# Four signals of TensorE's side pieces left out of a recurrent loop, and the last sum given to VectorE

## The chip, the cores and the metric

The kernel runs on one core of a Trainium2 chip, in float32. The metric is the device time of one execution in microseconds (us). Five engines have instruction streams of their own and meet only through semaphores: TensorE (PE in the profile, its weight loads PEld), VectorE (DVE), ScalarE (ACT), GpSimd (POOL) and SyncE (SP), which here issues the DMAs of the loop.

## The reference, cut to what matters

Two layers, one behind the other, each added to its input. The first is a gated state-space layer with a causal convolution of 16 taps, whose weights are `cond_1024`; the second a plain recurrent layer whose start is the same `cond_1024`.

```python
# x: (16, 256, 256) = batch, time, features; cond_1024: (16, 256)
conv = conv_b + sum(x_pad[:, k:k + L, :] * cond_1024[k] for k in range(16))
proj = conv @ Wp + bp
B_t, C_t = softplus(proj[..., :64]), tanh(proj[..., 64:])
u = x @ Ws + bs
state = decay * state + dt * B_t * u           # over time
x1 = x + (C_t * state) @ Wo + bo
h = tanh(h_prev @ Wh + x1 @ Wx + b)            # over time, 256 steps, one after the other
out = x1 + h
```

## The kernel before

**Tiling.** Features lie on the partitions in two halves (m or k = 0, 1 of 128). Time is cut into 16 blocks (n) of 16 steps (s), a block into two parts of 8 steps; i = 2n + part counts the 32 halves. The recurrence h of block n runs on TensorE and ScalarE, and in its shadow the first layer of later blocks is worked out: the convolution for blocks n + 3 and n + 2, projections for n + 2, the state scan and x1 for n + 1.

**A step.** TensorE's `step` (L450) multiplies the four quarters of `Wh` for one output half m and one input half k, four matmuls. For m = 0 it waits for `h_ready[0]`, runs k = 0, waits for `h_ready[1]`, runs k = 1 and signals `mm_ready[0]`; then m = 1 in the same way, which signals `mm_ready[1]`. ScalarE (`step`, L351) waits for `mm_ready[m]`, takes the tanh into `h` and signals `h_ready[m]`, twice a step. Both semaphores count up by one a step, so a value names a step of the whole run.

**The pieces.** While ScalarE takes the tanh, TensorE runs one piece of other work, the same in every block (loop at L514): behind s = 1 to 4 the convolution (`conv_group`, L400, one half k and one tap group g each), behind s = 5 to 7 and 13 to 15 `drive` (x1 @ Wx), behind s = 8 and 9 `outputs` (y @ Wo), behind s = 10 `inputs` (x @ Ws), behind s = 11 and 12 `project` (conv @ Wp); behind s = 0 none. Four of them signal with their last matmul: the second tap group of each half (`conv_summed[k]`, behind s = 2 and 4), the second output half (`output_ready`, behind s = 9) and the last projection (`z_ready`, behind s = 12).

**Who waits for these signals.** For `conv_summed`: VectorE's first tap on a block (`tap`, L680, from s = 8 on) and SyncE's `load_slots` (L166), since the slots hold one block. For `z_ready`: ScalarE's `absolutes` (L295, behind the tanh of s = 13), SyncE's `load_x_now` (L190) and VectorE's last tap on a block. For `output_ready`: VectorE's `residual` (L661: x1 = x + y @ Wo + bo), at s = 10 for the next block's first part and at s = 2 for the second, and `scan_out` (L651: y), which must not overwrite a y that is being read. Each engine's stream is written out by hand in the order of steps; an instruction that waits holds up all behind it on its engine. TensorE waits ahead of `drive` for `x1_ready` (s = 5 and 13) and, at the end of s = 7, for `y_ready`.

**The end.** GpSimd's `add_h` (L254) adds x1 and h of each half into one of four output buffers, when the half's last tanh is done, for m = 0 and then for m = 1; it signals `out_ready`, and SyncE's `store` (L196) sends the buffer off. The last half's `add_h` waits for the very last tanh.

Of the kernel before, what the change touches and what calls it, by code (L numbers as in the profile page):

```python
# [6 lines left out]
ALU = mybir.AluOpType  # L7
# [6 lines left out]
P = 128  # L14
B, T, D, N, TAPS = 16, 256, 256, 64, 16
Q = 32
W = 2 * Q
# [37 lines left out]
def build(nc, xb, xp, x4, x4_first, vec, Wps, Wo, Wxh, out):  # L55
    ctx = ExitStack()
    with ctx:  # L57
# [97 lines left out]


        @block.sync
        def _(sp):
# [7 lines left out]
            def load_slots(n):  # L166

                if n > 3:
                    sp.wait_ge(conv_summed[1], n)
                sp.dma_start(slots4[:, :, :, :, :].rearrange("p k c j n -> p (k c j n)"),  # L170
                             x4[n].rearrange("p k n -> p (k n)")).then_inc(slot_in, 16)
# [18 lines left out]
            def load_x_now(n):  # L190

                if n > 2:
                    sp.wait_ge(z_ready, n)
                sp.dma_start(x_now[:, :, :, :].rearrange("p k j n -> p (k j n)"), xb[n]).then_inc(x_now_in, 16)
# [18 lines left out]
            for n in range(BLOCKS):  # L213
                if n >= 1:
                    store(2 * n - 1)
                if n == 0:
                    sp.wait_ge(conv_summed[1], 4)
                    load_quarter(4, 0)
                elif n + 4 < BLOCKS:
                    load_slots(n + 4)  # L220
                if n + 4 == BLOCKS:
                    sp.wait_ge(conv_summed[1], BLOCKS)
                    sp.sem_inc(slot_in, 16 * 3)
                if n % 2 and (n + 5) // 2 < BLOCKS // 2:
                    load_x((n + 5) // 2)
                store(2 * n)
                if n == 0:
                    load_quarter(4, 1)
                    sp.wait_ge(output_ready, 2)
                    load_quarter(4, 2)  # L230
                if n + 3 < BLOCKS:
                    load_x_now(n + 3)
                if n == 0:
                    load_quarter(4, 3)
                    load_x(2)
                if n + 3 == BLOCKS:
                    sp.wait_ge(z_ready, BLOCKS)
                    sp.sem_inc(x_now_in, 16 * 2)
# [5 lines left out]
        @block.gpsimd  # L244
        def _(pool):
            pool.memset(ident[:, :], 0.0).then_inc(ident_ready, 1)
            for i, (shift, _) in enumerate(LOG1P):
                pool.memset(shifts[:, i:i + 1], shift).then_inc(shifts_ready, 1)
            for q in range(TILES):
                pool.wait_ge(ident_ready, q + 1)  # L250
                pool.affine_select(out=ident[:, :], in_=ident[:, :], compare_op=ALU.not_equal, fill=1.0,
                                   base=-q * Q, pattern=[[-1, Q]], channel_multiplier=1).then_inc(ident_ready, 1)

            def add_h(i):  # L254

                r, part = i % OUT_RING, i % 2
                if i >= OUT_RING:
                    pool.wait_ge(stored[r], 16 * (i // OUT_RING))
                for m in range(2):
                    pool.wait_ge(h_ready[m], 1 + 8 * (i + 1))  # L260
                    ins = pool.tensor_tensor(out_sb[:, r, m, :].rearrange("p (j t b) -> p j t b", j=2, t=8),  # L261
                                             x1[:, part, m, :].rearrange("p (j t b) -> p j t b", j=2, t=8),
                                             h[:, m, part * 8:part * 8 + 8, :].rearrange("p t (j b) -> p j t b", j=2), ALU.add)
                ins.then_inc(out_ready, 1)

            def carry(n):

                pool.wait_ge(tail_step, TAIL * (n + 1))
                pool.tensor_copy(state[:, :, 0], state[:, :, STEPS]).then_inc(carried, 1)  # L269

            carry(0)
            for n in range(BLOCKS):
                if n + 1 < BLOCKS:
                    carry(n + 1)
                add_h(2 * n)
                add_h(2 * n + 1)


        @block.scalar
        def _(act):  # L280
# [14 lines left out]
            def absolutes(n):  # L295
                act.wait_ge(z_ready, n + 1)
                if n == 0:
                    act.wait_ge(bp_ready, 1)
                else:
                    act.wait_ge(y_ready, 16 * n)  # L300
                nc.scalar.activation(z_abs[:, :], z_ps[:, 0:P], ACT.Abs, bias=bp2[:, 0:1]).then_inc(abs_ready, 1)  # L301
# [80 lines left out]
        def _(pe):  # L382
# [17 lines left out]
            def conv_group(to, src, k, g):  # L400

                first = CHUNK * (1 - g)
                for q in range(TILES):
                    last = nc.tensor.matmul(to[q * Q:(q + 1) * Q], diag[:, g, k * TILES + q, :],  # L404
                                            src[:, k, q, :, first:first + JCOLS],
                                            start=g == 0, stop=g == 1, skip_group_check=True)
                if g == 1:
                    last.then_inc(conv_summed[k], 1)

            def project(f, k, w=Q):  # L410

                for c in range(P // w):
# [4 lines left out]
                                            start=k == 0, stop=k == 1, skip_group_check=True)  # L417
                if f == 1 and k == 1:
                    last.then_inc(z_ready, 1)

# [9 lines left out]
            def outputs(m, w=Q):  # L430

                to = x1_ps.rearrange("p (m j n) -> p m j n", m=2, j=2)
                for j in range(2):
                    for c in range(P // w):
# [3 lines left out]
                                                start=True, stop=True, skip_group_check=True)  # L438
                if m == 1:
                    last.then_inc(output_ready, 1)  # L440

# [41 lines left out]
            for k in range(2):  # L483
                project(1, k)
            conv_early(1, 0)
            conv_early(1, 1)
            def conv_third(k):
                pe.wait_ge(third_in[k], 16)
                for g in range(2):
                    conv_group(rec_ps[1][k][:, 0:COLS].rearrange("p (j n) -> p j n", j=2), third4, k, g)  # L490

# [8 lines left out]
            outputs(0, P)  # L500
            outputs(1, P)
            for k in range(2):
                pe.wait_ge(conv_ready[k], 16 * 2)
                project(0, k, W)
            for k in range(2):
                project(1, k, W)
            pe.wait_ge(Wxh_in, 16)
# [52 lines left out]
        def _(dve):  # L560
# [90 lines left out]
            def scan_out(n):  # L651

                dve.wait_ge(tail_step, TAIL * (n + 1))
                if n:
                    dve.wait_ge(output_ready, n)
                nc.vector.scalar_tensor_tensor(out=y[:, :, :].rearrange("p t b -> p b t"),  # L656
# [4 lines left out]
            def residual(i, m):  # L661

                n, part = i // 2, i % 2
                if m == 0:
                    dve.wait_ge(output_ready, n + 1)
                    dve.wait_ge(x_fourth_in if n == 3 else x_in[n // 2], 16)
# [13 lines left out]
            def tap(n, i):  # L680
# [5 lines left out]
                if link == 0:  # L686
                    dve.wait_ge(conv_summed[k], n + 1)
                    dve.wait_ge(conv_ready[k], 16 * n)
# [4 lines left out]
                if last:  # L693
                    dve.wait_ge(z_ready, n)
                first = n * JCOLS - s * BH
# [34 lines left out]
            def join_second(k):  # L730
# [4 lines left out]
                nc.vector.tensor_tensor(conv[:, k, :, :], conv_acc[:, k, :, :], conv_ps[k], ALU.add  # L735
                                        ).then_inc(conv_ready[k], 16)

            for i in range(SET_UP):
# [20 lines left out]
            for n in range(BLOCKS):  # L759
                for s in range(STEPS):  # L760
# [33 lines left out]
                    if n + 2 == BLOCKS and s == 7:  # L794
                        dve.wait_ge(y_ready, 16 * BLOCKS)
                        dve.sem_inc(y_ready, 16)
                    if n + 1 == BLOCKS and s == 3:
                        dve.wait_ge(x1_ready, 8 * HALVES)
# [64 lines left out]
```

## Time and profile before

| | |
|---|---|
| median of 3 runs | 218.12 us (217.75 to 218.33) |
| the profiled execution | 218.73 us |
| its span, first to last instruction | 216.9 us |
| PE / PEld / DVE / ACT / POOL busy | 200.9 / 168.6 / 164.0 / 131.9 / 35.6 us |
| prologue, up to the first tanh of the recurrence | about 21.8 us |
| recurrence, 256 steps | about 192 us |

A line of the page or of a view names the engine, the line of the kernel, the operation, out<-in by the program's names, the shapes (partitions x elements) and a count. Busy time of TensorE is the time between the start of a matmul and its modelled end; matmuls overlap, so it is no measure of how full the engine is. In the timeline, instructions of one group that follow each other are merged into one row: the two tanh of a step are one row of 0.34 us, each of them 0.18. A name in brackets is what ended the engine's idle time ahead of the row; where nothing stands, the engine was busy just before.

### The profile page before, as it was taken

The numbers are of one execution on the slowest core, as the hardware profiler recorded it, in microseconds if no ns is written. First come the engines' busy times: TensorE is split into PE (matmuls) and PEld (weight loads), VectorE is DVE, ScalarE is ACT, GpSimd is POOL, SyncE is SP. The second block draws the span as 40 slices with busy tenths as digits, with TensorE's granted clock in tenths as the row PEclk, the third lists the DMA queues.
The fourth block names the chain that finished last, engine by engine and source line by source line (L and its number), as shares of the span: only waits on it lengthen the run. The fifth ranks groups of instructions, "written<-read, shape, count | busy, mean of one in ns | idle before, by whom it ended". The sixth has DMA issues, their size and how long they took to land.

```text
span 216.9 us, 24622 instructions
## 1 busy us (share of the span) xinstructions
PE 200.9 (93%) x11272; PEld 168.6 (78%) x11272; DVE 164.0 (76%) x477; ACT 131.9 (61%) x684; POOL 35.6 (16%) x93
## 2 busy tenths in 40 slices
PE   6899664999999999999999999999999999999994
PEld 6667553787888879797979797878888797979793
DVE  1687986689899998998999989898998989152200
ACT  2351632767666676758585857676666767585442
POOL 2000020121212111111211121211121112111111
PEclk9999999999999999999999999999999999999999
DMA  5998124665545736291628472655345011000000
GB/s 181 374 392 332 27 81 122 227 243 192 173 144 175 260 115 224 60 345 65 258 74 297 140 259 81 227 202 178 144 136 204 24 59 39 24 24 26 26 24 24
DMA packets 15157, 33.63 MB, mean 155 GB/s; under 512 B 1440, under 2 KB 10400, under 8 KB 13600
## 3 DMA queue, kind: packets, MB, share of 16 engines
q1 hardware_dynamic: 14544, 32.51, 44.1%
q10 hardware_dynamic: 592, 0.89, 1.2%
q8 instruction: 7, 0.11, 0.2%
q14 instruction: 14, 0.11, 0.2%
HBM read 29.20 MB, written 4.19 MB: 154 GB/s over the span
## 4 chain that ended last, share of the span: by engine, by line
PE 81%; issue 3%; DVE 2%; ACT 1%; POOL 0%; POOLq 0%; DVEq 0%
PE psum L456 38%; PE psum L447 14%; PE psum L404 12%; PE psum L436 7%; PE psum L414 7%; PE psum L425 4%; ACT h L357 1%; DVE conv_acc L703 1%; DVE y L656 0%; POOL out_sb L261 0%; DVE state L648 0%; POOLq L57 0%; DVE conv L703 0%; DVE state L635 0%; DVE z_log L619 0%
## 5 line engine op out<-in xcount | busy, mean ns | idle before, releaser
L456 PEld LDWEIGHTS psum<-h,Wxh_sb 128*32 128x32 f32 x8192 | 114.6, 110 | 35.9 <-ACT h L357 30.6
L456 PE MATMUL psum<-h,Wxh_sb 128*32 128x16 f32 x8192 | 124.1, 186 | 8.3 <-issue 2.8
L357 ACT ACTIVATE h<-psum 128x16 f32<-128x16 f32 x512 | 88.0, 184 | 68.9 <-PE psum L456 57.9
L703 DVE SCALAR_TENSOR_TENSOR conv_acc<-x_sb,params,conv_acc 128x256 f32<-128x256 f32 x168 | 76.6, 507 | 0.2
L447 PE MATMUL psum<-x,Wxh_sb 128*32 128x128 f32 (+1 forms) x1032 | 48.6, 276 | 0.0
L261 POOL TENSOR_TENSOR out_sb<-x,h 128x128 f32<-128x128 f32 x64 | 31.1, 508 | 94.7 <-ACT h L357 94.7
L404 PE MATMUL psum<-slots,diag 128*32 128x256 f32 x512 | 40.6, 383 | 0.0
L671 DVE SCALAR_TENSOR_TENSOR x<-psum,params,x_sb 128x128 f32<-128x128 f32 x64 | 19.4, 344 | 10.9 <-PE psum L436 8.2
L310 ACT ACTIVATE z_sq<-z_exp,shifts 128x128 f32<-128x128 f32 x64 | 24.8, 393 | 0.1
L447 PEld LDWEIGHTS psum<-x,Wxh_sb 128*32 128x32 f32 (+1 forms) x1032 | 24.7, 111 | 0.2 <-issue 0.2
L414 PE MATMUL psum<-conv,Wps_sb 128*32 128x128 f32 (+1 forms) x560 | 22.7, 274 | 0.0
L436 PE MATMUL psum<-y,Wo_sb 128*32 128x128 f32 (+1 forms) x520 | 21.4, 274 | 0.4 <-DVE y L656 0.4
L589 DVE COPY psum<-b_cols 128x128 f32<-128x128 f32 x32 | 7.9, 289 | 13.5 <-ACT h L357 13.3
L269 POOL COPY state<-state 128x8 f32<-128x8 f32 x16 | 3.2, 199 | 83.4 <-DVE state L648 83.4
L414 PEld LDWEIGHTS psum<-conv,Wps_sb 128*32 128x32 f32 (+1 forms) x560 | 14.5, 111 | 0.1
L619 DVE SCALAR_TENSOR_TENSOR z_log<-z_sq,z_log 128x128 f32<-128x128 f32 x48 | 13.6, 284 | 1.2 <-ACT z_sq L310 0.9
L436 PEld LDWEIGHTS psum<-y,Wo_sb 128*32 128x32 f32 (+1 forms) x520 | 13.6, 112 | 0.7 <-DVE y L656 0.7
L425 PE MATMUL psum<-x_now,Wps_sb 128*32 128x128 f32 x256 | 11.1, 278 | 1.7 <-issue 1.7
L703 DVE SCALAR_TENSOR_TENSOR conv_acc<-x_sb,params,psum 128x256 f32<-128x256 f32 x28 | 12.0, 467 | 0.7 <-PE psum L404 0.6
L703 DVE SCALAR_TENSOR_TENSOR conv<-x_sb,params,conv_acc 128x256 f32<-128x256 f32 x28 | 12.3, 477 | 0.0
L404 PEld LDWEIGHTS psum<-slots,diag 128*32 128x32 f32 x512 | 11.3, 110 | 0.0
L301 ACT ACTIVATE z_abs<-psum,bp 128x128 f32<-128x128 f32 x16 | 5.8, 363 | 5.5 <-PE psum L414 5.5
(52 smaller groups left out, 99.8 us busy)
## 6 DMA issues: line engine op xcount, KB each, us to landing
slots<-in_x SPq DMA_DIRECT2D x12, 1280.0 KB, 5.7
out_dram<-out_sb SPq DMA_DIRECT2D x32, 128.0 KB, 1.7
x_sb<-in_xp SPq DMA_DIRECT2D x7, 512.0 KB, 6.8
x_now<-in_xb SPq DMA_DIRECT2D x14, 256.0 KB, 2.6
early<-in_x_first SPq DMA_DIRECT2D x3, 512.0 KB, 9.3
third<-in_x SPq DMA_DIRECT2D x2, 640.0 KB, 11.8
slots<-in_x SPq DMA_DIRECT2D x4, 320.0 KB, 3.4
early<-in_x_first ACTq DMA_DIRECT2D x1, 512.0 KB, 6.5
```

The lines of the kernel that those rows point to most:

```text
L261: ins = pool.tensor_tensor(out_sb[:, r, m, :].rearrange("p (j t b) -> p j t b", j=2, t=8), x1[:, part, m, :].rearrange("p (j t b) -> p j t ...
L310: nc.scalar.activation(z_sq[:, i, :], z_exp[:, :], ACT.Square, scale=SQUARE_SCALE, bias=shifts[:, i:i + 1]).then_inc(squares_ready, 1)
L357: nc.scalar.activation(h[:, m, s, :].rearrange("p (j b) -> p j b", j=2), src, ACT.Tanh).then_inc(h_ready[m], 1)
L404: last = nc.tensor.matmul(to[q * Q:(q + 1) * Q], diag[:, g, k * TILES + q, :], src[:, k, q, :, first:first + JCOLS], start=g == 0, stop=g ...
L414: last = nc.tensor.matmul(z_ps[c * w:(c + 1) * w, f * P:(f + 1) * P].rearrange("p (b t) -> p t b", b=BH), Wps_sb[:, k, at:at + w], conv[:, ...
L425: last = nc.tensor.matmul(z_ps[c * w:(c + 1) * w, 2 * P:3 * P].rearrange("p (b t) -> p t b", b=BH), Wps_sb[:, k, at:at + w], src[:, k, c * ...
L436: last = nc.tensor.matmul(to[c * w:(c + 1) * w, m, j, :], Wo_sb[:, j, at:at + w], y[:, :, :].rearrange("p t b -> p (t b)"), start=True, st ...
L447: nc.tensor.matmul(rec_ps[part][m][q * w:(q + 1) * w, 0:HCOLS], Wx_sb[:, k, at:at + w], x1[:, part, k, :], start=False, stop=False, skip_g ...
L456: last = nc.tensor.matmul(to[q * Q:(q + 1) * Q], Wh_sb[:, k, at:at + Q], before, start=False, stop=k == 1, skip_group_check=True)
L619: nc.vector.scalar_tensor_tensor(out=z_log[:, :], in0=z_sq[:, i, :], scalar=LOG1P[i][1], in1=so_far[:, :], op0=ALU.add, op1=ALU.mult).then ...
L671: nc.vector.scalar_tensor_tensor(out=x1[:, part, m, :].rearrange("p (j n) -> p j n", j=2), in0=to, scalar=params[:, V_BO + m:V_BO + m + 1] ...
L703: ins = nc.vector.scalar_tensor_tensor(out=(conv if last else conv_acc)[:, k, :, :], in0=x_sb[:, k, :, first:first + JCOLS], scalar=params ...
```

## The change

The four signals of the pieces inside the loop are left out; those of the same helpers ahead of the loop stay, now attached by the caller. Whoever waited for a piece of the loop waits instead for `mm_ready[0]` of the step behind it: TensorE works in order, so the piece is done when half of the next step's matmuls are. Three helpers choose the wait: for the blocks whose pieces ran ahead of the loop the old semaphore, for the others `mm_ready[0]` at steps 3 and 5 (convolution, k = 0 and 1), 10 (outputs) and 13 (projections).

Apart from that, GpSimd no longer adds the last half. VectorE does so in four instructions: for each m the first seven of its eight steps, when the tanh of the last step but one is done, and then for each m the eighth step.

```diff
+        def wait_steps(engine, n, s):
+            engine.wait_ge(mm_ready[0], STEPS * n + s + 1)
+
+        def wait_summed(engine, k, n):
+            if n < 3:
+                engine.wait_ge(conv_summed[k], n + 1)
+            else:
+                wait_steps(engine, n - 3, 5 if k else 3)
+
+        def wait_projected(engine, n):
+            if n < 2:
+                engine.wait_ge(z_ready, n + 1)
+            else:
+                wait_steps(engine, n - 2, 13)
+
+        def wait_outputs(engine, n):
+            if n < 1:
+                engine.wait_ge(output_ready, n + 1)
+            else:
+                wait_steps(engine, n - 1, 10)
...
             def load_slots(n):
 
                 if n > 3:
-                    sp.wait_ge(conv_summed[1], n)
+                    wait_summed(sp, 1, n - 1)
...
             def load_x_now(n):
 
                 if n > 2:
-                    sp.wait_ge(z_ready, n)
+                    wait_projected(sp, n - 1)
...
                 add_h(2 * n)
-                add_h(2 * n + 1)
+                if n + 1 < BLOCKS:
+                    add_h(2 * n + 1)
...
             def absolutes(n):
-                act.wait_ge(z_ready, n + 1)
+                wait_projected(act, n)
...
-                if g == 1:
-                    last.then_inc(conv_summed[k], 1)
+                return last
...
-                if f == 1 and k == 1:
-                    last.then_inc(z_ready, 1)
+                return last
...
-                if m == 1:
-                    last.then_inc(output_ready, 1)
+                return last
...
                 if n:
-                    dve.wait_ge(output_ready, n)
+                    wait_outputs(dve, n - 1)
...
                 if m == 0:
-                    dve.wait_ge(output_ready, n + 1)
+                    wait_outputs(dve, n)
...
                 if link == 0:
-                    dve.wait_ge(conv_summed[k], n + 1)
+                    wait_summed(dve, k, n)
...
                 if last:
-                    dve.wait_ge(z_ready, n)
+                    wait_projected(dve, n - 1)
...
+            def add_last_half():
+
+                i = HALVES - 1
+                r = i % OUT_RING
+                dve.wait_ge(stored[r], 16 * (i // OUT_RING))
+                dve.wait_ge(out_ready, i)
+                for first, until in ((0, 7), (7, 8)):
+                    for m in range(2):
+                        dve.wait_ge(h_ready[m], 1 + 8 * i + until)
+                        ins = nc.vector.tensor_tensor(
+                            out_sb[:, r, m, :].rearrange("p (j t b) -> p j t b", j=2, t=8)[:, :, first:until, :],
+                            x1[:, 1, m, :].rearrange("p (j t b) -> p j t b", j=2, t=8)[:, :, first:until, :],
+                            h[:, m, 8 + first:8 + until, :].rearrange("p t (j b) -> p j t b", j=2), ALU.add)
+                ins.then_inc(out_ready, 1)
...
+                    if n + 1 == BLOCKS and s == STEPS - 1:
+                        add_last_half()
```

## Rows read from the trace of the kernel before

**Rows 1.** The page: busy time of each engine, and the chain that ended last.

```profile
PE 200.9 (93%) x11272; PEld 168.6 (78%) x11272; DVE 164.0 (76%) x477; ACT 131.9 (61%) x684; POOL 35.6 (16%) x93
...
PE 81%; issue 3%; DVE 2%; ACT 1%; POOL 0%; POOLq 0%; DVEq 0%
```

**Rows 2.** The tanh of L357 from 40.3 us on: min/median/max ns, first and last start.

```profile
L357 ACT ACTIVATE h<-psum x480: 184/184/187, 40.4 to 213.7; 128x16 f32<-128x16 f32 x160
```

**Rows 3.** Timeline of ScalarE, block 6, the tanh: start us, duration us, [idle before].

```profile
99.11 0.34 ACT L357 ACTIVATE h<-psum 128x16 f32<-128x16 f32 x2
...
99.83 0.34 ACT L357 ACTIVATE h<-psum 128x16 f32<-128x16 f32 x2
...
100.56 0.34 ACT L357 ACTIVATE h<-psum 128x16 f32<-128x16 f32 x2
...
102.01 0.34 ACT L357 ACTIVATE h<-psum 128x16 f32<-128x16 f32 x2
...
103.44 0.34 ACT L357 ACTIVATE h<-psum 128x16 f32<-128x16 f32 x2 [0.38 <-PE psum L456]
104.16 0.34 ACT L357 ACTIVATE h<-psum 128x16 f32<-128x16 f32 x2 [0.37 <-PE psum L456]
...
104.88 0.34 ACT L357 ACTIVATE h<-psum 128x16 f32<-128x16 f32 x2 [0.20 <-PE psum L456]
...
105.62 0.34 ACT L357 ACTIVATE h<-psum 128x16 f32<-128x16 f32 x2 [0.22 <-PE psum L456]
...
107.05 0.34 ACT L357 ACTIVATE h<-psum 128x16 f32<-128x16 f32 x2 [0.37 <-PE psum L456]
107.79 0.34 ACT L357 ACTIVATE h<-psum 128x16 f32<-128x16 f32 x2 [0.40 <-PE psum L456]
...
109.23 0.34 ACT L357 ACTIVATE h<-psum 128x16 f32<-128x16 f32 x2 [0.18 <-PE psum L456]
...
109.97 0.34 ACT L357 ACTIVATE h<-psum 128x16 f32<-128x16 f32 x2
```

**Rows 4.** Waits from 21 to 40.4 us (block 0): total us, times, longest us.

```profile
PEld psum L456 <- issue: 4.9, 4, 1.8
```

**Rows 5.** Timeline of VectorE, block 6.

```profile
102.95 0.46 DVE L656 SCALAR_TENSOR_TENSOR y<-z_tanh,logs_sp,state 128x128 f32<-128x128 f32 x1
...
105.52 0.61 DVE L671 SCALAR_TENSOR_TENSOR x<-psum,params,x_sb 128x128 f32<-128x128 f32 x2 [0.40 <-PE psum L436]
106.04 3.25 DVE L703 SCALAR_TENSOR_TENSOR conv_acc<-x_sb,params,conv_acc 128x256 f32<-128x256 f32 x8
109.51 0.49 DVE L589 COPY psum<-b_cols 128x128 f32<-128x128 f32 x2 [0.22 <-ACT h L357]
```

**Rows 6.** Timeline of SyncE, block 6: issues of two loads.

```profile
101.84 0.33 SPq L170 DMA_DIRECT2D slots<-in_x  x1
...
107.62 0.33 SPq L194 DMA_DIRECT2D x_now<-in_xb  x1
```

**Rows 7.** The page: DMA issues, KB each, median us to landing.

```profile
slots<-in_x SPq DMA_DIRECT2D x12, 1280.0 KB, 5.7
...
x_now<-in_xb SPq DMA_DIRECT2D x14, 256.0 KB, 2.6
```

**Rows 8.** Timeline of all engines at the end.

```profile
212.80 0.34 ACT L357 ACTIVATE h<-psum 128x16 f32<-128x16 f32 x2 [0.37 <-PE psum L456]
...
213.52 0.34 ACT L357 ACTIVATE h<-psum 128x16 f32<-128x16 f32 x2 [0.37 <-PE psum L456]
213.84 0.86 POOL L261 TENSOR_TENSOR out_sb<-x,h 128x128 f32<-128x128 f32 x2 [4.91 <-ACT h L357]
214.74 0.33 SPq L199 DMA_DIRECT2D out_dram<-out_sb  x1
```

**Rows 9.** Groups by line and shape: busy us, mean ns, idle before; two additions of VectorE.

```profile
L626 DVE TENSOR_TENSOR z_log<-z_log,z_relu 128x128 f32<-128x128 f32 x16 | 4.5, 283 | 0.5 <-ACT z_relu L314 0.4
...
L744 DVE TENSOR_TENSOR bp<-psum,params 128x2 f32<-128x2 f32 x1 | 0.1, 150 | 0.0
```

More of the change, by code:

```diff
@@ L216, in _ @@
                 if n == 0:
-                    sp.wait_ge(conv_summed[1], 4)
+                    wait_summed(sp, 1, 3)
                     load_quarter(4, 0)
@@ L221, in _ @@
                 if n + 4 == BLOCKS:
-                    sp.wait_ge(conv_summed[1], BLOCKS)
+                    wait_summed(sp, 1, BLOCKS - 1)
                     sp.sem_inc(slot_in, 16 * 3)
@@ L228, in _ @@
                     load_quarter(4, 1)
-                    sp.wait_ge(output_ready, 2)
+                    wait_outputs(sp, 1)
                     load_quarter(4, 2)
@@ L236, in _ @@
                 if n + 3 == BLOCKS:
-                    sp.wait_ge(z_ready, BLOCKS)
+                    wait_projected(sp, BLOCKS - 1)
                     sp.sem_inc(x_now_in, 16 * 2)
@@ L483, in _ @@
             for k in range(2):
-                project(1, k)
+                last = project(1, k)
+            last.then_inc(z_ready, 1)
             conv_early(1, 0)
@@ L489, in conv_third @@
                 for g in range(2):
-                    conv_group(rec_ps[1][k][:, 0:COLS].rearrange("p (j n) -> p j n", j=2), third4, k, g)
+                    last = conv_group(rec_ps[1][k][:, 0:COLS].rearrange("p (j n) -> p j n", j=2), third4, k, g)
+                last.then_inc(conv_summed[k], 1)
             conv_third(0)
@@ L500, in _ @@
             outputs(0, P)
-            outputs(1, P)
+            outputs(1, P).then_inc(output_ready, 1)
             for k in range(2):
@@ L505, in _ @@
             for k in range(2):
-                project(1, k, W)
+                last = project(1, k, W)
+            last.then_inc(z_ready, 1)
             pe.wait_ge(Wxh_in, 16)
```

## The prediction

> **What bounds the kernel now.** I read the page first, for the shares of the engines and the chain that ended last. TensorE is busy 93% of the span and holds 81% of the chain [rows 1]. That can't be taken as "TensorE is full": between two steps it always has a piece of other work queued, so it looks busy whether or not the piece costs anything. So the second view is the timeline of ScalarE in one block, because a step ends with its two tanh: the distance from one pair of tanh to the next is the length of a step. The 480 tanh of blocks 1 to 15 start between 40.4 and 213.7 us [rows 2], which is (173.3 - 0.16) / 239 = 0.724 us a step, 11.59 us a block. Block 6 stands for the others [rows 3]; s counts its 16 steps from the pair at 98.39 us, so s = 1 starts at 99.11 and s = 0 of block 7 at 109.97.
>
> What the reader is to see there: the steps are not equally long. From s = 5 to s = 9 (102.01 to 104.88) four steps take 2.87 us, 0.718 each. From s = 1 to s = 5 (99.11 to 102.01) they take 2.90, and from s = 9 to s = 13 (104.88 to 107.79) 2.91. The idle time of ScalarE ahead of its pair says the same: 0.37 or 0.38 at s = 7, 8 and 12, 0.40 at s = 13. In the code the pieces behind s = 2, 4, 9 and 12 are those whose last matmul signals, and the long steps are those right behind them: 2 to 3 is 0.73 where 1 to 2 is 0.72, 9 to 10 is 0.74 where 8 to 9 is 0.72, 12 to 13 is 0.74. The controls are near: `outputs(0)` behind s = 8 and `outputs(1)` behind s = 9 have the same matmuls on the same operands' shapes, and only the second signals; so have `project(0, k)` behind s = 11 and `project(1, k)` behind s = 12. A wait of TensorE doesn't sort them: it waits for the loads behind s = 1 and s = 4 alike, and s = 1 to 2 is short. So a signal of a piece lengthens the next step: (2.90 - 2.87) / 2 = 0.015 us for a convolution piece, (2.91 - 2.87) / 2 = 0.02 for the others, 0.07 a block, each sum good to 0.01. The long end of a block is something else: s = 13 to the next s = 0 takes 2.18 instead of 2.15, with no signal in it, and stays.
>
> **Part 1, four signals less per block.** All four fall away in the loop: 0.03 + 0.04 = 0.07 us a block. In blocks 1 to 15 nothing else ends last in those steps, so 15 x 0.07 = 1.05 us come off the end. In block 0 TensorE stands in stalls of its own, 4.9 us before its weight loads in which it waits for nothing that the profile shows [rows 4]; a signal ahead of such a stall may be covered by it, so that block gives 0 to 0.07, and I take 0.04. Bounds: the removed signal could be worth nothing, if its price goes over to the step's own signal, now watched by more engines (below); and from the rounding of the sums at most 0.09 a block, 1.4 in all.
>
> The Trainium skill, page "TensorE: Matmul & The Clock Gate", section "The cost: per-tile semaphore tail", says that increments on completion serialize at 26.3 ns each. That has the sign of the rows, but the rows give 15 to 20 ns; by its figure 60 signals would be an estimated 1.58 us instead of 1.05. The skill also speaks against it: "Advanced Engine Details and Errata", section "DMA Bandwidth Details", gives about one cycle for an increment on this chip, by which nothing would be gained here; of the two, the rows are nearer to the first.
>
> **Part 2, the later waits.** Each consumer that waited for a piece now waits for the first half of the next step's matmuls (`mm_ready[0]`), which is known when the next pair of tanh starts.
> - ScalarE's `absolutes` stands behind step 13's tanh in its program, which has waited for that very value: 0.
> - VectorE's residual at s = 10 [rows 5] started at 105.52 after 0.40 idle for the piece. It will start about when the pair of s = 10 starts, 105.60 to 105.65, so 0.08 to 0.13 later; I take 0.11. Queued behind it are its second half, then eight taps (3.25 us), then the prefill at 109.51, which has 0.22 idle ahead of it because it waits for a tanh. That wait will end 0.04 earlier (the signals of s = 9 and 12), so 0.22 - 0.04 - 0.11 = 0.07 us of cover is left and the next block's chain starts no later. TensorE needs this x1 only at s = 13 (107.79); it is there at 105.52 + 0.61 + 0.11 = 106.24. Uncovered, the 0.11 would be 1.6 us over 15 blocks.
> - The end of VectorE's chain is y, at 102.95 + 0.46 = 103.41 [rows 5]; TensorE asks for it ahead of step 8, which it starts anyway only when the first tanh of 103.44 is done (184 ns [rows 2], so 103.63). These 0.22 us shrink by the 0.03 of s = 2 and 4: 0.19 left.
> - SyncE's load of the slots goes at 101.84 [rows 6] and will go with step 5, near 102.01: 0.17 later. It takes 5.7 us [rows 7] and would land by 107.8; TensorE reads it behind s = 1 of the next block, after 110.2. The load of x_now goes at 107.62, will go near 107.79, takes 2.6 us, and is wanted behind s = 4 of the next block. Queued behind each of the two on SyncE is a store, which by the code waits for a half that is complete two or three steps later still (s = 8 and the next block's s = 0). Cost 0; the cover is over 2 us.
> - The other consumers (taps, `scan_out`, the odd residuals) wait for something a block or several steps old: 0.
>
> So nothing is owed; bounds 0 to +0.1 us a block.
>
> **Part 3, the last sum.** Now [rows 8]: the last pair of tanh is 213.52 to 213.86, GpSimd adds the two halves from 213.84 to 214.70, and SyncE issues the store at 214.74. After the change VectorE adds seven of the eight steps of each half when the pair of s = 14 is done (212.80 + 0.34 = 213.14): two instructions of 112 elements, under 0.28 us each [rows 9], beside the last step's matmuls, on an engine with nothing else to do by then; their end near 213.6 is covered by the last tanh. If that cover were gone, they would add under 0.1. Behind the last tanh stands one instruction of 16 elements. VectorE starts 0.10 us after a tanh that it waits for: the prefill at 109.51 [rows 5] after the first tanh of 109.23, which ends at 109.41 [rows 3]. For its duration no row exists: 0.15 us for an addition of 2 elements, 0.283 for one of 128 [rows 9]; 16 is nearer to the first, on the line between them 0.165. So 213.86 + 0.10 + 0.165 = 214.125 instead of 214.70: 0.575 us. With the ends of the price it is 0.59 to 0.46, and 0.3 if both short additions had to follow the last tanh at the dear price. GpSimd's work disappears from the end; nobody else waits for it.
>
> **Sum.** 1.05 + 0.04 + 0.575 = 1.66 us. The profiled execution took 218.73 us with a span of 216.9; it would take 217.07 with 215.3. It lies 0.61 above the median of the runs, 218.12; the same gain off the median gives 216.46.
>
> **Rivals.**
> - Only the tail pays. The 15 to 20 ns belong to the place or to a signal's price that now falls on `mm_ready[0]`, which VectorE watches at s = 10 and SyncE at s = 5 and 13. Against it: the pairs of pieces above differ in the signal alone, and the first tanh at s = 7 is watched by GpSimd as well as by TensorE while the step behind it is short. Time: 218.12 - 0.575 = 217.55.
> - Only the signals pay. VectorE's short additions have strided operands that the trace doesn't show on that engine, and if they cost as much as GpSimd's, the end stays. Time: 218.12 - 1.09 = 217.03.
> - Slower: VectorE's chain takes the bound over. The later residual eats the covers of 0.18 ahead of the prefill and 0.19 ahead of y; beyond 0.37 us of delay each block grows by the rest, over some 14 blocks. It outweighs the gain from 0.37 + 1.66 / 14 = 0.49 us of delay; at a whole step (0.72) the time is 216.46 + 14 x 0.35 = 221.4. For it: the chain from the residual round to y has few gaps, and an addition or tap that runs beside GpSimd takes longer. Against it: the delay by the rows is 0.11.
>
> **How the numbers follow.** Forecast 0.75, tail only 0.12, signals only 0.07, slower 0.04, and 0.02 for anything else. A measurement of this kernel can tell about 0.3%, 0.65 us, from no change: faster is below 217.47, which holds the forecast, signals only and a little of tail only: 0.84. Within 0.3% are the rest of tail only and a small excess of part 2: 0.11. Slower: 0.05. The range reaches from the largest gains (1.4 + 0.59, or the scatter of the runs of 0.4 below the forecast) to the time of tail only: 216.0 to 217.6.
>
> **What would show it.** In the timeline of ScalarE the steps from 2 to 3, 4 to 5, 9 to 10 and 12 to 13 take 0.72 like the rest, the block 11.52; a 0.73 or 0.74 left there is the first rival. VectorE's residual at s = 10 waits some 0.5 us instead of 0.40, the prefill 0.05 to 0.1 instead of 0.22; TensorE waiting for y ahead of step 8 is the third rival. At the end two additions of 16 elements lie around the last tanh, and the store goes 0.3 us after it instead of 0.88; a store later than 0.6 after it is the second rival. The prediction is wrong if a step behind a piece without a signal is longer than now.

## The result, and the profile after

Median 216.84 us (216.51 to 218.98, 7 runs) against 218.75 us of the kernel before on the same chip (217.75 to 219.25, 7 runs): ratio 0.993, 95% interval 0.9904 to 0.9956 (the two medians alone would give 0.991). The forecast of 216.46 against 218.12 is a ratio of 0.9924. The profiled execution took 216.66 us with a span of 214.8 us.

First the tanh of blocks 1 to 15 (line L382 now; view as [rows 2]) and ScalarE's timeline of block 6, which answers to [rows 3]: s = 1 at 98.40, s = 0 of block 7 at 109.19.

```profile
L382 ACT ACTIVATE h<-psum x480: 184/184/188, 40.1 to 212.2; 128x16 f32<-128x16 f32 x160
```

```profile
98.40 0.34 ACT L382 ACTIVATE h<-psum 128x16 f32<-128x16 f32 x2
99.12 0.34 ACT L382 ACTIVATE h<-psum 128x16 f32<-128x16 f32 x2
99.83 0.35 ACT L382 ACTIVATE h<-psum 128x16 f32<-128x16 f32 x2
...
101.27 0.34 ACT L382 ACTIVATE h<-psum 128x16 f32<-128x16 f32 x2
...
104.14 0.34 ACT L382 ACTIVATE h<-psum 128x16 f32<-128x16 f32 x2 [0.20 <-PE psum L478]
104.86 0.34 ACT L382 ACTIVATE h<-psum 128x16 f32<-128x16 f32 x2 [0.20 <-PE psum L478]
...
106.30 0.34 ACT L382 ACTIVATE h<-psum 128x16 f32<-128x16 f32 x2 [0.37 <-PE psum L478]
107.02 0.34 ACT L382 ACTIVATE h<-psum 128x16 f32<-128x16 f32 x2 [0.38 <-PE psum L478]
...
109.19 0.34 ACT L382 ACTIVATE h<-psum 128x16 f32<-128x16 f32 x2
```

The reader is to see that the steps are now alike: s = 1 to 5 takes 2.87 us (2.90 in [rows 3]), s = 9 to 13 takes 2.88 (2.91), and the idle time ahead of s = 13 is 0.38 instead of 0.40. What is left over is the end of the block: s = 13 to the next s = 0 still takes 2.17; no run here was about that.

VectorE in the same block, answering to [rows 5], and the end of the run, answering to [rows 8]:

```profile
102.23 0.46 DVE L681 SCALAR_TENSOR_TENSOR y<-z_tanh,logs_sp,state 128x128 f32<-128x128 f32 x1
...
104.92 0.61 DVE L696 SCALAR_TENSOR_TENSOR x<-psum,params,x_sb 128x128 f32<-128x128 f32 x2 [0.54 <-PE psum L478]
105.44 3.25 DVE L728 SCALAR_TENSOR_TENSOR conv_acc<-x_sb,params,conv_acc 128x256 f32<-128x256 f32 x8
108.74 0.49 DVE L614 COPY psum<-b_cols 128x128 f32<-128x128 f32 x2
```

```profile
211.35 0.34 ACT L382 ACTIVATE h<-psum 128x16 f32<-128x16 f32 x2 [0.37 <-PE psum L478]
...
211.66 0.46 DVE L772 TENSOR_TENSOR out_sb<-x,h 128x112 f32<-128x112 f32 x2 [9.19 <-ACT h L382]
...
212.07 0.34 ACT L382 ACTIVATE h<-psum 128x16 f32<-128x16 f32 x2 [0.37 <-PE psum L478]
212.28 0.33 DVE L772 TENSOR_TENSOR out_sb<-x,h 128x16 f32<-128x16 f32 x2 [0.16 <-ACT h L382]
212.64 0.33 SPq L223 DMA_DIRECT2D out_dram<-out_sb  x1
```

The residual waits 0.54 us instead of 0.40 and starts after the tanh of s = 10 (104.86) instead of before it; the prefill's idle time is too small now to be shown (0.04 us by the trace). At the end the last tanh is done at 212.41 and the store goes at 212.64, 0.23 us later; before it was 0.87 (213.86 to 214.74).

The table cuts each profiled execution where the cause changes, all in us: up to the first tanh of the recurrence; block 0; blocks 1 to 15 (first tanh of block 1 to the end of the last tanh); from the end of the last tanh to the store; and from the end of the last tanh to the end of the span, which takes the store's column in. The cuts are starts and ends of rows as above, which the trace has to the nanosecond. The experiments below use the same cuts.

| kernel | to first tanh | block 0 | blocks 1 to 15 | last tanh to store | last tanh to the end |
|---|---|---|---|---|---|
| before | 21.78 | 18.65 | 173.43 | 0.87 | 3.07 |
| after | 21.44 | 18.66 | 172.31 | 0.23 | 2.41 |
| signals only (e1) | 21.64 | 18.69 | 172.34 | 0.88 | 3.06 |
| last sum only (e2) | 21.80 | 18.39 | 173.43 | 0.24 | 2.42 |
| signals kept, later waits (e3) | 21.97 | 18.37 | 173.47 | 0.24 | 2.43 |
| 15 signals a block (e4) | 20.66 | 21.11 | 174.93 | 0.24 | 2.42 |
| first matmul signals (e5) | 20.57 | 20.84 | 172.82 | 0.23 | 2.42 |
| each matmul signals (e6) | 21.40 | 19.57 | 179.05 | 0.24 | 2.41 |
| residual a step later (e7) | 21.49 | 18.67 | 174.39 | 0.24 | 2.42 |
| residual half a step later (e8) | 21.72 | 18.11 | 172.33 | 0.24 | 2.42 |
| placed signals (e9) | 20.64 | 18.66 | 173.97 | 0.24 | 2.43 |
| whole sum on VectorE (e10) | 20.69 | 20.06 | 172.72 | 0.49 | 2.68 |

From before to after, blocks 1 to 15 give 1.113 us and the end 0.654. The remaining 0.34 of the 2.1 us by which the spans differ lies ahead of the recurrence, where the change has nothing to gain, and that stretch moves by more than a microsecond among the kernels of the table (20.57 to 21.97). So the change is worth 1.77 us by its own stretches, 0.8% of 218.75. Two rows of blocks 1 to 15 hold a stretch of low clock at their start and can't be compared as they stand: in block 1 of e6 the granted clock was 0.50 up to 43.4 us, and three steps there took 0.93 us more than in the other blocks; in block 1 of e10 two steps took 0.34 more.

### The profile page after: what moved, and what is told of

Its sections match the earlier page's. It is cut to its first block, busy times and chain, and to the rows that moved or that the text cites. A ratio compares the mean times of both kernels' runs of the same rounds, so it can differ in the third digit from the quotient of the medians.

```text
span 214.8 us, 24624 instructions
## 1 busy us (share of the span) xinstructions
PE 201.0 (94%) x11272; PEld 168.7 (79%) x11272; DVE 164.7 (77%) x481; ACT 131.9 (61%) x684; POOL 34.7 (16%) x91
## 4 chain that ended last, share of the span: by engine, by line
PE 82%; DVE 2%; issue 2%; ACT 1%; DVEq 0%
PE psum L478 38%; PE psum L469 14%; PE psum L429 12%; PE psum L459 7%; PE psum L438 7%; PE psum L448 4%; ACT h L382 1%; DVE conv_acc L728 1%; DVE y L681 0%; DVE state L673 0%; DVE conv L728 0%; DVE state L660 0%; DVE out_sb L772 0%; DVE z_log L644 0%; DVE z_log L651 0%
## 5 line engine op out<-in xcount | busy, mean ns | idle before, releaser
L382 ACT ACTIVATE h<-psum 128x16 f32<-128x16 f32 x512 | 88.0, 184 | 67.7 <-PE psum L478 57.2
L285 POOL TENSOR_TENSOR out_sb<-x,h 128x128 f32<-128x128 f32 x62 | 30.3, 510 | 88.9 <-ACT h L382 88.9
L459 PE MATMUL psum<-y,Wo_sb 128*32 128x128 f32 (+1 forms) x520 | 22.4, 282 | 0.4 <-DVE y L681 0.4
L459 PEld LDWEIGHTS psum<-y,Wo_sb 128*32 128x32 f32 (+1 forms) x520 | 14.2, 115 | 0.7 <-DVE y L681 0.7
```

What stands on the lines that cost most here:

```text
L382: nc.scalar.activation(h[:, m, s, :].rearrange("p (j b) -> p j b", j=2), src, ACT.Tanh).then_inc(h_ready[m], 1)
L459: last = nc.tensor.matmul(to[c * w:(c + 1) * w, m, j, :], Wo_sb[:, j, at:at + w], y[:, :, :].rearrange("p t b -> p (t b)"), start=True, st ...
```

## The experiments

A "dummy" is a semaphore that nobody waits for (`heard_by_none`). Lengths of steps in nanoseconds are medians over blocks 1 to 15 of the distance between the first tanh of one step and of the next, worked out from the starts in the trace; the rows show the same to 0.01 us. e5, e6, e8, e9 and e10 are one execution each, so they are read by their steps and stretches and not by a ratio.

### The two halves apart

e1, the signals only:

```diff
-                if n + 1 < BLOCKS:
-                    add_h(2 * n + 1)
+                add_h(2 * n + 1)
...
-                    if n + 1 == BLOCKS and s == STEPS - 1:
-                        add_last_half()
```

> The changed kernel with the last half's sum back on GpSimd: the four signals per block are away, the end is as before. Theory (a piece's signal lengthens the next step by 15 to 20 ns, 0.07 us a block): all steps of blocks 1 to 15 take 0.718 us except the one from s = 15 to s = 0, 1.1 us less than before, ratio 0.995; the store goes 0.87 us after the last tanh. Rival (only the tail pays): ratio 1.000.

Ratio 0.9967 (0.9939 to 0.9996). All steps take 717 or 718 ns but the last of a block (745); blocks 1 to 15 take 172.34 us, 1.09 less than before. The end as before, the store 0.88 after the last tanh:

```profile
212.32 0.34 ACT L381 ACTIVATE h<-psum 128x16 f32<-128x16 f32 x2 [0.37 <-PE psum L477]
212.65 0.86 POOL L285 TENSOR_TENSOR out_sb<-x,h 128x128 f32<-128x128 f32 x2 [4.87 <-ACT h L381]
213.54 0.33 SPq L223 DMA_DIRECT2D out_dram<-out_sb  x1
```

e2, the last sum only:

```diff
 # the kernel before
-                add_h(2 * n + 1)
+                if n + 1 < BLOCKS:
+                    add_h(2 * n + 1)
...
+                    if n + 1 == BLOCKS and s == STEPS - 1:
+                        add_last_half()
```

> The kernel before with the last half's sum on VectorE and nothing else changed. Theory: the steps behind s = 2, 4, 9 and 12 keep their 0.733 and 0.738 us, the store goes 0.23 us after the last tanh instead of 0.87: 0.64 us less, ratio 0.997. Rival (only the signals pay): ratio 1.000. Rival (the two gains get in each other's way): this one and the one without signals don't add up to the changed kernel's 0.992.

Ratio 0.9951 (0.992 to 0.9981). Steps behind s = 2, 4, 9 and 12 take 733, 733, 738 and 738 ns, blocks 1 to 15 take 173.43 us, to the hundredth what they took before; the end is 0.64 shorter. The halves add up: 1.09 + 0.64 = 1.73 against 1.77 together. Both pay, and neither hides the other. The ratios alone can't tell this: they give the smaller half the larger gain (0.9951 against 0.9967), and their intervals overlap.

### The signal or the wait

e3 keeps the waits of the change and lets the same four pieces signal again, to the dummy:

```diff
-                        conv_group(conv_ps[(s - 1) // 2], slots4, (s - 1) // 2, (s - 1) % 2)
+                        last = conv_group(conv_ps[(s - 1) // 2], slots4, (s - 1) // 2, (s - 1) % 2)
+                        if s in (2, 4):
+                            last.then_inc(heard_by_none, 1)
 # in the same way outputs behind s = 9 and project behind s = 12
```

> The changed kernel, all waits on the step as in it, but the four pieces of a block signal again with their last matmul, to a semaphore that nobody waits for. Theory (the price is the signal's own): the steps behind s = 2, 4, 9 and 12 are back at 0.733 and 0.738 us, and only the tail's 0.64 us is left, ratio 0.997. Rival (the gain comes from the consumers' later waits, or the price is that of the engines that the signal wakes): all steps 0.718, ratio 0.992 as the changed kernel.

Ratio 0.9988 (0.9956 to 1.0019), and in the trace 733, 733, 738 and 738 ns again, blocks 1 to 15 at 173.47 us. ScalarE's timeline, block 6, s = 2 and 3, 9 and 10:

```profile
99.74 0.34 ACT L383 ACTIVATE h<-psum 128x16 f32<-128x16 f32 x2
100.47 0.34 ACT L383 ACTIVATE h<-psum 128x16 f32<-128x16 f32 x2
...
104.80 0.34 ACT L383 ACTIVATE h<-psum 128x16 f32<-128x16 f32 x2 [0.20 <-PE psum L479]
105.54 0.34 ACT L383 ACTIVATE h<-psum 128x16 f32<-128x16 f32 x2 [0.22 <-PE psum L479]
```

A signal that wakes nobody costs all of the old price. The waits, and how many engines watch `mm_ready[0]`, cost nothing that can be seen (173.47 against 173.43 us of e2, which has the old waits).

What the signal delays can be read off TensorE. Timeline of TensorE in block 6, the matmuls of step 10, first of the kernel before, then of the changed one:

```profile
105.21 0.45 PE L456 MATMUL psum<-h,Wxh_sb 128*32 128x16 f32 x31
```

```profile
104.47 0.45 PE L478 MATMUL psum<-h,Wxh_sb 128*32 128x16 f32 x31
```

They start 0.33 us after the tanh of s = 9 in both (104.88 and 104.14), with the signal and without. By the trace the last matmul that `mm_ready[0]` stands for also starts the same 0.468 us after that tanh (in the other blocks to 0.003, and in e6 below as well, where the step takes 0.816), and yet the tanh of s = 10 follows after 0.738 us in the one and 0.717 in the other. So the signal of a piece doesn't hold up the matmuls of the step: it delays what comes behind them, the step's own signal.

### What in the signal costs

e4 gives every piece behind s = 1 to 15 a signal on its last matmul, e5 the same four pieces one on their first, e6 one on each of their matmuls. `piece` is the list of a piece's matmuls:

```diff
+                    if piece:                                   # e4
+                        piece[-1].then_inc(heard_by_none, 1)
...
+                    if s in (2, 4, 9, 12):                      # e5
+                        piece[0].then_inc(heard_by_none, 1)
...
+                    if s in (2, 4, 9, 12):                      # e6
+                        for one in piece:
+                            one.then_inc(heard_by_none, 1)
```

> The changed kernel, in which every piece behind s = 1 to 15 signals with its last matmul to a semaphore that nobody waits for: 15 signals a block instead of none. Theory (each signal lengthens the next step by 15 to 20 ns, whatever the piece): a block of 11.51 + 15 x 0.0175 = 11.77 us, 3.9 us more than the changed kernel over 15 blocks, ratio to the kernel before about 1.010. Rival (it matters only where little time lies between the piece's end and the step's own signal): steps behind the short pieces (s = 5, 7, 13, 15, four matmuls of drive) stay at 0.718, about 2.9 us more, ratio 1.006.

Blocks 1 to 15 take 174.93 us, 2.62 more than after; the ratio to before is 1.0032 (0.9999 to 1.0065). The theory's 3.9 us is missed, the rival's 2.9 is nearer. ScalarE's timeline, s = 5 to 9 of block 6:

```profile
103.86 0.34 ACT L383 ACTIVATE h<-psum 128x16 f32<-128x16 f32 x2
104.58 0.34 ACT L383 ACTIVATE h<-psum 128x16 f32<-128x16 f32 x2 [0.38 <-PE psum L484]
105.31 0.34 ACT L383 ACTIVATE h<-psum 128x16 f32<-128x16 f32 x2 [0.40 <-PE psum L484]
106.03 0.34 ACT L383 ACTIVATE h<-psum 128x16 f32<-128x16 f32 x2 [0.38 <-PE psum L484]
106.77 0.34 ACT L383 ACTIVATE h<-psum 128x16 f32<-128x16 f32 x2 [0.22 <-PE psum L484]
```

Behind s = 6 and 8, pieces of eight matmuls, the step is 738 ns; behind s = 5, 7 and 13, pieces of four short matmuls that are over early (TensorE starts the step's matmuls 0.24 us after the tanh there, behind s = 6 0.33), it stays at 718. So it is not the count of signals. The price isn't the same throughout either: with this many signals it is 10 ns behind s = 2 to 4, 15 behind s = 1 and s = 9 to 12, and 5 behind the short piece of s = 15 (750 against 745), where e3 had 15 and 20 for the pieces that they share. No run shows why.

> The changed kernel, in which the same four pieces as before signal, but with their first matmul instead of the last, to a semaphore that nobody waits for. Theory (a piece's signal delays the next step's own signal only when it is sent shortly ahead of it): steps behind s = 2, 4, 9 and 12 stay at 0.718 us, blocks 1 to 15 take 172.3 us as in the changed kernel. Rival (every signal costs TensorE 15 to 20 ns, wherever it stands): 0.733 and 0.738 as before, 173.4 us.

718 behind s = 9 and 12, but 733 behind s = 2 and 4 as with the last matmul; blocks 1 to 15 take 172.82 us, neither 172.3 nor 173.4. The theory is right for the pieces of eight and wrong for those of four. Timeline, s = 2 and 3, 9 and 10:

```profile
100.59 0.34 ACT L383 ACTIVATE h<-psum 128x16 f32<-128x16 f32 x2
101.32 0.35 ACT L383 ACTIVATE h<-psum 128x16 f32<-128x16 f32 x2
...
105.64 0.34 ACT L383 ACTIVATE h<-psum 128x16 f32<-128x16 f32 x2 [0.20 <-PE psum L484]
106.36 0.34 ACT L383 ACTIVATE h<-psum 128x16 f32<-128x16 f32 x2 [0.20 <-PE psum L484]
```

By the trace the four matmuls of a convolution piece overlap (they start within 0.03 us of each other, and each of their records lasts 0.38), so that the first ends almost when the last does; of eight, the first four end some 0.22 us ahead of the last four.

> The changed kernel, in which every matmul of the same four pieces signals: 4 signals behind s = 2 and 4, 8 behind s = 9 and 12. Theory (signals are sent one after the other, and those of the last matmuls, which end nearly together, queue ahead of the step's own signal): each of the last four adds 15 to 26 ns, the next step takes 0.718 + 0.06 to 0.10 us, a block 0.24 to 0.42 more, blocks 1 to 15 some 3.6 to 6.3 us more than 172.3. Rival (one signal at the end sets the whole price): 0.733 and 0.738 as with one signal, 173.4 us.

811 ns behind s = 2 and 4, 816 behind s = 9 and 12; the four steps of a block make 0.38 us, 5.73 in 15 blocks, inside the theory's 3.6 to 6.3. (The stretch, 179.05 us, is 6.7 longer than after, because it holds the 0.93 us of low clock in block 1.) Timeline, s = 2 and 3, 9 and 10:

```profile
102.87 0.34 ACT L383 ACTIVATE h<-psum 128x16 f32<-128x16 f32 x2
103.68 0.34 ACT L383 ACTIVATE h<-psum 128x16 f32<-128x16 f32 x2 [0.18 <-PE psum L484]
...
108.08 0.34 ACT L383 ACTIVATE h<-psum 128x16 f32<-128x16 f32 x2 [0.20 <-PE psum L484]
108.89 0.34 ACT L383 ACTIVATE h<-psum 128x16 f32<-128x16 f32 x2 [0.30 <-PE psum L484]
```

811 - 718 = 93 = 15 + 3 x 26, and 816 - 718 = 98 = 20 + 3 x 26: the numbers fit signals of the last four matmuls that go out one after the other, 26 ns each, with the next step's own behind them and a part of the first one hidden. That pieces of eight cost hardly more than pieces of four says that the first four signals are gone by then. What makes the others last so long isn't seen: by the trace, whose ends of matmuls are modelled, the matmul with the step's own signal ends 0.12 us behind the piece's last one, time enough for four signals of 26 ns. The Trainium skill's 26.3 ns a signal ("TensorE: Matmul & The Clock Gate", "The cost: per-tile semaphore tail") agrees with each further signal; for a single one e3's rows have 15 to 20.

e9 tests that by placing signals; the changed kernel with

```diff
+                    for at in {2: (0, 3), 4: (2, 3), 9: (3,), 12: (4,)}.get(s, ()):
+                        piece[at].then_inc(heard_by_none, 1)
```

> The changed kernel with signals that nobody waits for at chosen matmuls: behind s = 2 the first and the fourth of the convolution's four, behind s = 4 the third and the fourth, behind s = 9 the fourth of eight, behind s = 12 the fifth of eight. Theory (the last four matmuls of a piece run side by side, one in each quarter of the array, and end together; a signal of any of them queues ahead of the next step's own, the first costs 15 to 20 ns, each further one 26): the next steps take 0.759, 0.759, 0.718 and 0.738 us. Rival (only the signal of the piece's last matmul and the distance to it count): 0.733 at s = 4 or less, 0.718 at s = 12.

759, 759, 718 and 738 ns: all four as the theory had them. Timeline, s = 2 and 3, 9 and 10, 12 and 13:

```profile
98.88 0.34 ACT L383 ACTIVATE h<-psum 128x16 f32<-128x16 f32 x2
99.64 0.34 ACT L383 ACTIVATE h<-psum 128x16 f32<-128x16 f32 x2
...
103.98 0.34 ACT L383 ACTIVATE h<-psum 128x16 f32<-128x16 f32 x2 [0.20 <-PE psum L484]
104.70 0.34 ACT L383 ACTIVATE h<-psum 128x16 f32<-128x16 f32 x2 [0.20 <-PE psum L484]
...
106.14 0.34 ACT L383 ACTIVATE h<-psum 128x16 f32<-128x16 f32 x2 [0.38 <-PE psum L484]
106.87 0.34 ACT L383 ACTIVATE h<-psum 128x16 f32<-128x16 f32 x2 [0.40 <-PE psum L484]
```

By 718 ns behind s = 9 the fourth of eight is free, by 738 behind s = 12 the fifth of eight costs what the last does. A piece of eight could thus signal for nothing when its first four matmuls are done.

### How much air the later wait has

e7 and e8 let the residual at s = 10 wait longer than the change does:

```diff
-                    wait_outputs(dve, n)
+                    if n and part == 0:
+                        wait_steps(dve, n - 1, 11)                            # e7
+                        dve.wait_ge(mm_ready[1], STEPS * (n - 1) + 11)        # e8, instead
+                    else:
+                        wait_outputs(dve, n)
```

> The changed kernel, in which VectorE's residual at s = 10 waits for step 11 instead of step 10, 0.72 us later still. Theory (the covers left are 0.04 us ahead of the prefill and 0.2 us ahead of y, and what goes beyond comes back in each block): TensorE waits for y ahead of step 8, each of the some 12 blocks in which VectorE's taps fill it grows by 0.72 - 0.24 = 0.45 to 0.5 us, 5.4 to 6 us more than the changed kernel, ratio to the kernel before about 1.018. Rival (VectorE's chain has more air than that): less than 2 us more, ratio below 1.002.

Ratio to before 1.0026 (0.9996 to 1.0055). Blocks 1 to 15 take 174.39 us, 2.08 more than after: neither the theory's 5.4 to 6 nor below the rival's 2, though near to it. The stall is where the theory put it. Waits from 52 to 192 us and ScalarE's timeline, s = 7 and 8 of block 6:

```profile
PE psum L478 <- DVE y L681: 2.4, 12, 0.3
```

```profile
103.39 0.34 ACT L382 ACTIVATE h<-psum 128x16 f32<-128x16 f32 x2 [0.37 <-PE psum L478]
104.27 0.34 ACT L382 ACTIVATE h<-psum 128x16 f32<-128x16 f32 x2 [0.54 <-PE psum L478]
```

TensorE waits for y in 12 blocks, and step 7 to 8 takes 0.88 instead of 0.72, 0.16 a block. Of the 0.72 us of delay 0.56 were covered, not 0.24; e8 shows where.

> The changed kernel, in which the residual at s = 10 waits for the second half of step 10's matmuls instead of the first, 0.16 us later. Theory (covers of 0.04 and 0.2 us): 0.12 us reach y, TensorE doesn't wait for it but in a block in which y comes late anyway; blocks 1 to 15 take 172.3 to 172.5 us. Rival (the cover is used up already): 0.12 us in each of 12 blocks, 173.8 us.

172.33 us, as the changed kernel, but not by the covers of the expectation. VectorE, block 6, answering to [rows 5]:

```profile
104.83 0.61 DVE L699 SCALAR_TENSOR_TENSOR x<-psum,params,x_sb 128x128 f32<-128x128 f32 x2 [0.69 <-PE psum L478]
105.36 3.25 DVE L731 SCALAR_TENSOR_TENSOR conv_acc<-x_sb,params,conv_acc 128x256 f32<-128x256 f32 x8
108.53 0.48 DVE L614 COPY psum<-b_cols 128x128 f32<-128x128 f32 x2
```

From the first of the eight taps to the prefill are 3.47 us in the kernel before [rows 5], 3.30 in the changed one, and 3.17 here, which is eight times the 0.396 us at which the taps themselves follow each other; in e7 they are 3.16. A tap lasts 0.48: on this chain an instruction starts 0.08 us before the one ahead of it has ended. So the cover ahead of the prefill is what the starts can still move together, 0.30 us before and 0.13 after, and not the idle time of 0.22 and 0.04. Of this run's 0.16 us of delay 0.13 end there and 0.03 pass. Those end at the third factor of `z_log`, which starts 0.03 us behind the end of a square of ScalarE's in these three kernels (in all blocks but one), and y ends 0.20 us ahead of the end of the tanh that TensorE waits for, exactly as in the changed kernel. By medians of the trace the changed kernel has covers of 0.13 ahead of the prefill, 0.05 at that factor, 0.14 ahead of the state's update and 0.20 ahead of y: 0.52 of the 0.56 that e7 found.

### What the last sum gains

e10 leaves the seven eighths ahead of the last tanh out:

```diff
-                for first, until in ((0, 7), (7, 8)):
+                for first, until in ((0, 8),):
```

> The changed kernel, in which VectorE adds the last half in two instructions of 128 elements behind the last tanh, without the seven eighths ahead. Theory (both the engine and the split pay): the additions take 0.28 us instead of 0.175, the store goes some 0.38 us after the last tanh, between 0.235 of the changed kernel and 0.874 of the kernel before, so about 0.15 of the 0.64 us is the split's and 0.5 the engine's. Rival (it is the split that pays): 0.6 us or more after the last tanh.

```profile
213.13 0.34 ACT L382 ACTIVATE h<-psum 128x16 f32<-128x16 f32 x2 [0.38 <-PE psum L478]
213.44 0.49 DVE L772 TENSOR_TENSOR out_sb<-x,h 128x128 f32<-128x128 f32 x2 [9.89 <-ACT h L382]
213.97 0.33 SPq L223 DMA_DIRECT2D out_dram<-out_sb  x1
```

The store goes 0.49 us after the last tanh (213.47), later than the expected 0.38 and earlier than the rival's 0.6. So of 0.64 us the engine brings 0.38 and the split 0.26. The additions took 0.29 and 0.28, as expected; what was missed is their start, 0.13 us after the first tanh's end (213.31 to 213.44) where the changed kernel's short addition starts 0.03 after it (212.25 to 212.28). Here the addition has three waits in front of it, for the buffer, for GpSimd's sums and for the tanh; in the changed kernel the first two are passed with the seven eighths, and only the wait for the tanh is left. The changed kernel's first long addition, behind the same three waits, also starts 0.13 us after its tanh (211.53 to 211.66). In the trace an instruction of VectorE's own for the waits stands ahead of each of these two, and none ahead of the short ones; that this is the cause was not tried by itself.

## Why the prediction was right

- **The bound.** Right: the steps set the time, TensorE's 93% [rows 1] did not (it is 94% in a shorter span), and the length of a step is read off ScalarE [rows 3].
- **The time itself.** That the median falls near the forecast is in part luck: the time up to the first tanh and block 0 differ by up to 1.4 and 3.0 us among the kernels of the table, more than the change is worth. What bears the forecast out is blocks 1 to 15 and the end, each to 0.1 us.
- **Part 1.** Right in place and size: 1.05 us foreseen for blocks 1 to 15, 1.11 measured (1.09 in e1). e3 shows that it is the signal. The reading "a signal lengthens the next step by 15 to 20 ns" was too plain: it does so only from the last four matmuls of a piece, and further ones cost 26 (e6, e9); behind the pieces of four short matmuls it costs 0 to 5 (e4). Of the Trainium skill's two figures the one of about a cycle ("Advanced Engine Details and Errata", "DMA Bandwidth Details"), which stands among figures of the DMA, doesn't hold for these signals of TensorE.
- **Block 0.** The 0.04 us were not to be found: 18.65 and 18.66 us, and 18.1 to 21.1 among the experiments. Its stalls move by more than any of this.
- **Part 2.** Right that nothing is owed, wrong in two sizes, which worked against each other; that is luck too. The residual starts 0.16 us later against the tanh of s = 10 (0.10 ahead of it before, 0.06 behind it now), not 0.11. And the covers were counted too small: e7 asks 0.88 us of VectorE against the kernel before (0.16 + 0.72) and pays 0.16 for it, so 0.72 were covered where the text had 0.37. It took the prefill's idle time of 0.22 for the whole cover there, where 0.30 can be taken up, and left out the two at the third factor and at the state's update (e8). In one block of the twelve the margin was thin all the same: in block 9, where a residual starts late in both kernels (0.24 us idle, for which the view names no engine), y ends 0.044 us ahead before and 0.005 after.
- **Part 3.** Right in mechanism, 0.64 instead of 0.575 us. The short addition takes 0.174 to 0.177 (0.165 foreseen); the mis-sized term is VectorE's start, 0.03 us after the tanh instead of the 0.10 read from the prefill.
- **The rivals.** "Only the tail pays" falls with e1 and e3, "only the signals pay" with e2. "Slower" has the right place, y ahead of step 8, but the price was too high: a step of delay more than the change's costs 2.08 us against it, and leaves a ratio of 1.0026 instead of the 221 us that the text gave for 0.72.

## What to carry to other kernels

Where a recurrence's period is set by a signal, look at what else signals on the same engine just ahead of it: a signal sent shortly ahead of it can delay it, here by 15 to 20 ns, whether anybody waits for that signal or not, and a later signal that is sent anyway can stand in for it when the engine works in order. Compare steps of a loop that differ in one thing before believing a busy share; 15 ns a step show in a timeline when the steps are otherwise alike. Count the cover ahead of an instruction from start to start, not by the idle time shown: here the idle time was 0.08 us short. At the end of a kernel, do ahead of the last dependency all that doesn't need it, and let as few waits as possible stand right in front of the last instruction (here 0.03 us from the tanh to the start with one wait, 0.13 with three).

## What the runs showed of the hardware

Two things beyond the signals. First, the clock of TensorE in block 0. Stretches of the changed kernel's profile and of the kernel before: busy time of PE, PEld, DVE, ACT, POOL, then the granted clock, the DMA share and GB/s.

```profile
28.00:30.00 2.00, 0.19 (x14) 0.20 (x14) 1.81 (x6) 0.00 (x0) 0.80 (x3) 1.00 0.00 0
...
31.00:32.00 1.00, 1.00 (x52) 1.00 (x46) 0.15 (x1) 0.42 (x3) 0.00 (x0) 0.50 0.59 146
```

```profile
28.00:30.00 2.00, 0.65 (x48) 0.38 (x36) 1.81 (x7) 0.34 (x2) 0.45 (x2) 1.00 0.03 8
...
31.00:32.00 1.00, 1.00 (x68) 1.00 (x61) 0.50 (x2) 0.80 (x6) 0.00 (x0) 1.00 0.39 129
```

In the changed kernel the granted clock fell to 0.50, its level of 1.2 GHz, behind a stretch in which TensorE was idle for most of the time, and two steps took 1.20 and 1.28 us instead of 0.72 and 0.74; in the kernel before it stayed at 1.00. It is one reason why block 0 differs from run to run. Second, a fp32 addition of 128 x 16 elements on VectorE takes 0.174 to 0.177 us. The Trainium skill, "VectorE: DVE Perf Modes", section "The TRN2 errata — SBUF-src ops pay a fixed extra latency per instruction", has the formula (N + 151) / 0.96 for it, checked there at 512 and 2048 elements; for 16 it gives an estimated 174 ns, and these rows agree.
